# An attention denominator's reciprocal as a power on GpSimd, its product with the numerator on VectorE

### What does this kernel compute?

```python
rkv = x @ W_rkv + b_rkv
r, k, v = split(rkv, 3)
r = sigmoid(r); k = exp(k); kv = k * v
# u1, u2: scans along the 512 tokens, u[t] = lam * u[t-1] + kv[t] (or k[t])
x = (u1 + gamma * kv) / (u2 + gamma * k + 1e-06) * r
out = x @ W_o + b_o
```

### What does the change do?

den_r is raised to the power -1 by GpSimd's tensor_tensor with a column of minus ones, broadcast along the 512 columns, directly after den_r is made. The product num * inv moves from GpSimd to VectorE, to the place where the reciprocal stood. The numerator's sum stays on GpSimd, ahead of the gathers of the iteration instead of behind them. Semaphores follow (num_summed is new). ScalarE scales the numerator's part (gamma_kv) ahead of normalise(i) instead of behind it, and the bound of the output scatters is held in one register.

```diff
--- before.py
+++ after.py
@@ -145,6 +145,7 @@
         wrkv = sb("wrkv", [D, 3 * P])
         wo = sb("wo", [P, D])
         den_eps = sb("den_eps", [P, 1])
+        minus_one = sb("minus_one", [P, 1])
         bo_row = sb("bo_row", [1, BT * D])
         bo_hi = sb("bo_hi", [1, BT * D], F32R)
         bo_lo = sb("bo_lo", [1, BT * D], F32R)
@@ -352,6 +353,7 @@
         num_ready = sem("num_ready")
         den_ready = sem("den_ready")
         inv_ready = sem("inv_ready")
+        num_summed = sem("num_summed")
         gate_ready = sem("gate_ready")
         att_done = sem("att_done")
         x1_ready = sem("x1_ready")
@@ -464,7 +466,9 @@
             step.mark(pool.iota(rank_code[:, :, :], [[-1, E], [0, TILES]], base=E, channel_multiplier=0, **low))
             step.mark(pool.iota(iota_j[:, :], [[0, 1]], base=0, channel_multiplier=1, **low))
             step.mark(pool.iota(offset[:, 0, :], [[REGION * P, E]], base=0, channel_multiplier=0, **low))
+            step.mark(pool.memset(minus_one[:, :], -1.0))
             step.after(step.mark(pool.memset(empty_row[:, :], 0.0)))
+            last_token = pool.to_reg(TOKENS - 1)
             pool.memset(empty_row[:, TOKEN:TOKEN + 1].bitcast(I32), TOKENS).then_inc(rows_filled, 1)
             for b in range(B):
 
@@ -502,7 +506,7 @@
                 pool.wait_ge(y_ready, SLOT_TILES + j + 1)
                 token = slot_rows2[:, j, TOKEN:TOKEN + 1].bitcast(I32)
                 pool.indirect_dma_start(out_rows, bass.IndirectOffsetOnAxis(ap=token, axis=0),
-                                        out_buf(j), None, bounds_check=TOKENS - 1,
+                                        out_buf(j), None, bounds_check=last_token,
                                         oob_is_err=False).then_inc(out_stored, 16)
 
             def denominator(b):
@@ -511,21 +515,17 @@
                 pool.wait_ge(ex_ready, b + 1)
                 step.after(step.mark(pool.tensor_tensor(den[:, :], u_k[:, b % 2, :], gk[:, b % 2, :], ALU.add)))
                 if b >= 2:
-                    pool.wait_ge(inv_ready, b - 1)
+                    pool.wait_ge(gate_ready, b - 1)
                 pool.tensor_tensor(den_r[:, b % 2, :], den[:, :], ex_r1[:, b % 2, :], ALU.mult).then_inc(den_ready, 1)
-
-            def gated(b):
-
-                if b < DVE_SUMS:
-                    pool.wait_ge(num_ready, b + 1)
-                else:
-                    pool.wait_ge(gkv_ready, b - DVE_SUMS + 1)
-                    pool.wait_ge(u_kv_ready, b + 1)
-                    step.after(step.mark(pool.tensor_tensor(num[:, b % 2, :], num[:, b % 2, :], u_kv[:, b % 2, :], ALU.add)))
-                pool.wait_ge(inv_ready, b + 1)
-                if b >= 2:
-                    pool.wait_ge(att_done, b - 1)
-                pool.tensor_tensor(gate_t[:, b % 2, :], num[:, b % 2, :], inv[:, b % 2, :], ALU.mult).then_inc(gate_ready, 1)
+                pool.wait_ge(den_ready, b + 1)
+                pool.tensor_tensor(inv[:, b % 2, :], den_r[:, b % 2, :], minus_one[:, :].to_broadcast([P, L]),
+                                   ALU.pow).then_inc(inv_ready, 1)
+
+            def num_sum(b):
+
+                pool.wait_ge(gkv_ready, b - DVE_SUMS + 1)
+                pool.wait_ge(u_kv_ready, b + 1)
+                pool.tensor_tensor(num[:, b % 2, :], num[:, b % 2, :], u_kv[:, b % 2, :], ALU.add).then_inc(num_summed, 1)
 
             pool.wait_ge(route_ready, 1)
             pool.wait_ge(xn_stored, 16 * B)
@@ -542,6 +542,8 @@
             for i in range(B + 2):
                 if 2 <= i < B + 2:
                     denominator(i - 2)
+                if DVE_SUMS + 2 <= i < B + 2:
+                    num_sum(i - 2)
                 if i + Y_AHEAD < B:
                     for t in range(BT * (i + Y_AHEAD), BT * (i + Y_AHEAD + 1)):
                         gather_y(t)
@@ -550,8 +552,6 @@
                     scatter_rows(0)
                 if i in (8, 9):
                     scatter_rows(i - 7)
-                if 2 <= i < B + 2:
-                    gated(i - 2)
             for b in range(3, B):
                 scatter_rows(b)
             for j in range(SLOT_TILES):
@@ -744,9 +744,9 @@
                 seed(ROW_GROUPS + i, rows[i % 2])
                 if i > 0:
                     normalise_ffn(i - 1)
-                normalise(i)
                 if DVE_SUMS + 2 <= i < B + 2:
                     gamma_kv(i - 2)
+                normalise(i)
                 if 1 <= i <= B:
                     keys(i - 1)
                 if i < B:
@@ -1167,8 +1167,8 @@
                 a = rows_2(r, a)
                 if s is not None:
                     dve.wait_ge(kv_ready, s + 1)
-                    if s >= 2:
-                        dve.wait_ge(gate_ready, s - 1)
+                    if s >= DVE_SUMS + 2:
+                        dve.wait_ge(num_summed, s - DVE_SUMS - 1)
                     v.tensor_tensor_scan(u_kv[:, s % 2, :], lam_row[:, :], kv[:, :], 0.0, ALU.mult, ALU.add).then_inc(u_kv_ready, 1)
                 a = rows_3(r, a)
                 next_moment()
@@ -1202,10 +1202,14 @@
                 next_moment()
                 rows_9(r, BT * (i - DEPTH) if i >= DEPTH else None, a)
                 if s is not None:
+                    dve.wait_ge(inv_ready, s + 1)
+                    if s >= DVE_SUMS:
+                        dve.wait_ge(num_summed, s - DVE_SUMS + 1)
+                    else:
+                        dve.wait_ge(num_ready, s + 1)
                     if s >= 2:
-                        dve.wait_ge(gate_ready, s - 1)
-                    dve.wait_ge(den_ready, s + 1)
-                    v.reciprocal(inv[:, s % 2, :], den_r[:, s % 2, :]).then_inc(inv_ready, 1)
+                        dve.wait_ge(att_done, s - 1)
+                    v.tensor_tensor(gate_t[:, s % 2, :], num[:, s % 2, :], inv[:, s % 2, :], ALU.mult).then_inc(gate_ready, 1)
                 if i < 3:
                     attention_moments(i + 1, range(BT))
                 if i == 5:
```

### What did one profiled run look like?

One profiled execution on the slowest core, in us unless ns is written; L12 is line 12 of the kernel. 1 busy time (PEld: TensorE's weight loads), 2 busy tenths in 40 slices (PEclk: granted clock), 3 DMA queues, 4 the chain that ended last, 5 costly groups with the idle time before them and its releaser, 6 DMA issues.

```text
span 352.8 us, 5604 instructions
## 1 busy us (share of the span) xinstructions
PE 244.1 (69%) x1269; PEld 185.0 (52%) x1269; DVE 238.4 (68%) x755; ACT 184.6 (52%) x490; POOL 199.3 (56%) x211
## 2 busy tenths in 40 slices
PE   4990586999999063745595475683465687989983
PEld 3990445988888021223353253362343476868862
DVE  4868933565655265999999998999836453546541
ACT  2577134877886034506338266343207385768761
POOL 6340074665660574786695467688761735546655
PEclk9999998999999787695876867855555989999995
DMA  7992011332342111001100000001133334211100
GB/s 201 292 295 86 0 45 39 84 86 74 83 87 72 53 52 37 20 12 30 31 4 26 2 1 33 9 25 35 43 101 85 117 104 129 80 39 39 46 24 10
DMA packets 27880, 23.20 MB, mean 66 GB/s; under 512 B 4538, under 2 KB 24137, under 8 KB 27848
## 3 DMA queue, kind: packets, MB, share of 16 engines
q1 hardware_dynamic: 23304, 13.71, 13.8%
q0 software_dynamic: 4544, 9.12, 9.3%
HBM read 13.04 MB, written 10.23 MB: 66 GB/s over the span
## 4 chain that ended last, share of the span: by engine, by line
PE 42%; DVE 31%; issue 9%; ACT 6%; DMA 4%; another core or an unknown queue 3%; POOL 3%; ACTq 0%; POOLq 0%; DVEq 0%
PE y_ps L1339 9%; PE up_ps L1312 6%; DVE down_raw L1208 5%; PE up_ps L1314 5%; PE up_ps L1313 5%; PE ht_ps L1328 4%; DVE rows_stats L772 3%; PE tr L1303 3%; DMA gathered<-xn_scratch,src_tok 2%; PE tr L1243 2%; POOL x_xn L496 2%; PE up_ps L1257 2%; DVE up_raw L1159 2%; PE up_ps L1394 2%
## 5 line engine op out<-in xcount | busy, mean ns | idle before, releaser
L480 POOL DMA_INDIRECT gathered<-xn_scratch,src_tok x39 | 37.0, 949 | 45.6 <-DVE src_tok L994 22.8
L1012 DVE TENSOR_TENSOR hid<-up_ps,silu 128x256 f32<-128x256 f32 x78 | 33.1, 424 | 43.7 <-ACT silu L626 20.5
L1339 PEld LDWEIGHTS y_ps<-down_half,ht 128*128 128x128 f32 x312 | 45.9, 197 | 14.5 <-issue 10.3
L1339 PE MATMUL y_ps<-down_half,ht 128*128 x312 | 50.2, 286 | 4.1 <-issue 2.2
L504 POOL DMA_INDIRECT out<-rows_mem,x_xn x36 | 35.4, 983 | 30.3 <-issue 15.8
L1312 PE MATMUL up_ps<-up_hi,xt_hi 128*128 x78 | 39.4, 505 | 10.0 <-DVE xt_lo L1003 7.5
L496 POOL DMA_INDIRECT x_xn<-y_scratch,pos_i x32 | 33.0, 1030 | 21.6 <-DMA y_scratch<-y_out 12.8
L618 ACT ACTIVATE xt_hi<-tr,cols 128x128 fp32r<-128x128 f32 x78 | 28.7, 369 | 30.1 <-PE tr L1303 28.2
L1003 DVE SCALAR_TENSOR_TENSOR xt_lo<-tr,cols,xt_hi 128x128 fp32r<-128x128 f32 x78 | 27.0, 347 | 24.4 <-ACT xt_hi L618 20.9
L491 POOL DMA_INDIRECT slot_scratch<-rows_mem,pos x32 | 32.6, 1020 | 18.0 <-DVE pos L898 9.1
L609 ACT ACTIVATE rows_log<-rows_arg 128x12 f32<-128x12 f32 x12 | 2.5, 212 | 68.9 <-DVE rows_arg L802 50.3
(11 more groups left out here) (224 smaller groups left out, 610.0 us busy)
## 6 DMA issues: line engine op xcount, KB each, us to landing
x_xn<-slot_scratch SPq DMA_DIRECT2D x39, 72.0 KB, 1.9
y_scratch<-y_out SPq DMA_DIRECT2D x13, 192.0 KB
x_xn<-in_L_attn_inputs SPq DMA_DIRECT2D x8, 256.0 KB, 4.6
up_raw<-in_L_ffn_up_w SPq DMA_DIRECT2D x1, 2048.0 KB, 9.3
xn_scratch<-x_xn SPq DMA_DIRECT2D x8, 256.0 KB, 3.6
slot_scratch<-empty_row SPq DMA_DIRECT2D x9, 72.0 KB, 3.0
gathered<-xn_scratch,src_tok POOLq DMA_INDIRECT x39
out<-rows_mem,x_xn POOLq DMA_INDIRECT x36
```

The source lines that it names most:

```text
L480: pool.indirect_dma_start(gathered[:, j % GATHER_BUFS, :], None, xn_dram, bass.IndirectOffsetOnAxis(ap=src_tok[:, j:j + 1], axis=0)).then_ ...
L1012: v.tensor_tensor(hid[:, n % HID_BUFS, :], up_ps[n % 2][:, 0:HID], silu[:, n % 2, :], ALU.mult).then_inc(hid_ready, 1)
L1339: last = mm(y_ps[n % 2][:, 0:D], ht[:, n % HT_BUFS, c * P:(c + 1) * P], down_half[:, at], start=c == 0, stop=c == 1)
```

### How fast was the old version?

| | before |
|---|---|
| time, median of 3 runs | 354.98 us (354.21 to 355.39) |
| the profiled execution: its time, its span | 354.53 us, 352.8 us |
| VectorE (DVE) busy over the span | 238.4 us, 68% |
| GpSimd (POOL) busy over the span | 199.3 us, 56% |
| from 130 to 250 us: VectorE, GpSimd, TensorE, ScalarE busy | 112.1, 83.4, 70.3, 53.1 us of 120 |
| granted TensorE clock, mean | 0.839 |

### Did it help?

| | before | after |
|---|---|---|
| time, median of 10 runs | 354.6 us (353.7 to 358.1) | 979.9 us (978.6 to 981.7) |
| profiled execution: time, span | 354.53, 352.8 us | 977.55, 975.8 us |
| GpSimd busy over the span | 199.3 us, 56% | 845.2 us, 87% |
| VectorE busy over the span | 238.4 us, 68% | 213.3 us, 22% |

The kernel takes 2.76 times as long as before (95% interval 2.753 to 2.769). Some executions run in a slower state of the chip, and a ratio given with an interval leaves them out, so it can differ a little from the ratio of two medians.

A forecast was written before the change was run, and what follows sets the result against it. The prediction took VectorE to bound the attention stage: 21 us saved there, less stops by GpSimd's longer work, left 8 to 15 us. Taking the low end because GpSimd's batch was also full, it forecast 346 us, range 335 to 380 us.

The forecast's parts named there:

- costs about what the reciprocal does, 3.3 us: Attention stage, GpSimd: the power assumed to take 3.3 us, so GpSimd's tile operations grow by 1.6 us a batch, 13 us in all.
- a long software routine: Way to a slower kernel: a power of 6.5 us on GpSimd, eight batches ending 26 us later, at 381 us; slower 0.38.
- break-even: Power price at which the gain vanishes: about 4.4 us if all it adds stops VectorE, somewhat higher if half does.
- A batch is as long as GpSimd's list of work: Attention stage: GpSimd's gathers, tile operations and power fill 13.9 us a batch, or 17.1 us with a 6.5 us power.
- the prediction's slower rival: Attention stage: with a power of 6.5 us GpSimd's batch becomes 17.1 us against 13.8, ending at 381 us; slower 0.38.
- The gain of 8 to 15 us: Attention stage: what is left of VectorE's 21 us after GpSimd's added time stops VectorE; the low end was taken.
- the 21 us that VectorE saves: Attention stage: reciprocal of 3.34 us replaced by a product of 0.67 us, saving 2.67 us a batch over eight batches.
- GpSimd and VectorE shut each other out: Attention stage: half to all of the 13 us added to GpSimd's tile operations would stop VectorE.
- The hoisted bound and the earlier scaling on ScalarE: Output scatters' bound held ready and numerator scaled earlier on ScalarE: estimated at less than 1 us.

### Why was the prediction wrong?

The main cause of the measured outcome is the price of the power on GpSimd: 82.1 us for a tile of 128 x 512, where the reciprocal on VectorE took 3.34 us. Eight powers are 657 us, they run one after the other on the engine that then bounds the stage, and a batch of the attention takes 91.6 us in place of 13.8. With nothing but the power exchanged for a product on GpSimd, the kernel took 357.5 us beside 360.0 of the kernel before on the same chip; with the power on half the columns it took 658.3 us; with the power on GpSimd as the only change, and the product of numerator and reciprocal left there too, it took 978.8 us.

Point by point:

- **The step that failed: the power "costs about what the reciprocal does, 3.3 us".** No row of the kernel before had a power, and the sum took the price of the same mathematics on another engine. It was 25 times too small. The prediction said that the price was open, and named a long software routine as the strongest way to a slower kernel, but sized it at 6.5 us, 13 times too small, and so the end of the range, 380 us, was 600 us short. The break-even that it worked out, a power of about 4.4 us, was the useful number: the real price lies far beyond it.
- **A batch is as long as GpSimd's list of work.** This was the mechanism of the prediction's slower rival, and it is what happened: 82.1 us of power and 9.5 us of the rest make the 91.6 us.
- **The gain of 8 to 15 us, out of the 21 us that VectorE saves.** The product did take 0.69 us in place of 3.34, near the 0.67 us that was taken, and VectorE's busy time over the execution fell from 238.4 to 220.2 us, by 18.2 of the 21 us. But with a product of 1.08 us in the power's place, the kernel gained about half a per cent, some 2 us of 360. So the net gain was over-sized too, and the change had little to win even at that price. The traces of the kernel before and of that kernel show two things. First, the batches came closer together, but by less than VectorE saved. Their sums with the attention's output (x_xn, L1192) start 13.6 us apart before and 12.7 us with the product, 1.0 us less, where VectorE saved 2.65 us a batch. VectorE's waits with the product, 130 to 250 us (us in total, times, longest), and a piece of the chain of waits (start us, us, what):

```profile
DVE x_xn L1192 <- PE ht_ps L1408: 5.1, 4, 2.7
DVE up_raw L1159 <- ACT up_raw L703: 5.1, 4, 1.7
```

```profile
173.70 1.25 ACT xa L723 x3
175.00 1.11 PE tr L1388 x4
176.12 0.85 PE tr L1247 x4
176.97 1.90 PE up_ps L1398 x2
...
182.43 1.10 PE ht_ps L1408 x8
```

  VectorE now waits for the attention's output product and for ScalarE's exponentials, 5.1 us each, where the kernel before had 1.1 us and none of these. The chain takes this way, from the normalised rows over transposes and projections to the output product, about 10 us long, in four of the batches, and in two in the kernel before. That this loop through ScalarE, TensorE and back to VectorE keeps part of the gain away is a reading of the trace; no run shortened it. Second, what the stage had won was lost again at its end. The last two of these sums in the kernel before, then the same two with the product and the line at which VectorE waits longest behind them (start us, us, what, wait before it):

```profile
240.59 0.69 DVE L1192 TENSOR_TENSOR x_xn<-x_xn,ht_ps 128x512 f32<-128x512 f32 x1
255.08 0.69 DVE L1192 TENSOR_TENSOR x_xn<-x_xn,ht_ps 128x512 f32<-128x512 f32 x1
```

```profile
234.02 0.69 DVE L1192 TENSOR_TENSOR x_xn<-x_xn,ht_ps 128x512 f32<-128x512 f32 x1 [1.49 <-PE ht_ps L1408]
...
254.18 0.69 DVE L1192 TENSOR_TENSOR x_xn<-x_xn,ht_ps 128x512 f32<-128x512 f32 x1 [3.88 <-issue]
...
261.95 0.17 DVE L785 TENSOR_SCALAR rows_mean<-rows_mean 128x8 f32<-128x8 f32 x1 [4.53 <-remote]
```

  With the product the seventh sum starts 6.6 us earlier than before, the eighth only 0.9 us, and the last line (at 259.92 us before) 2.0 us later. In between VectorE waits 3.3, 3.9 and 4.5 us, where the kernel before waits 0.95, 0 and 2.15 us. What these waits are for isn't shown, as the profile names no engine for them, and these are two single executions, with spans of 352.8 and 353.6 us.
- **"GpSimd and VectorE shut each other out".** Half to all of the power's extra time was counted as time in which VectorE stands still. Measured, a power of 82 us held VectorE up in its first 1.1 to 1.4 us alone (see the last section). So this part of the sum stood for a cost that is hardly there for the power, and it was too small to matter. For GpSimd's sums and products the hold-up is real.

The range left out the outcome because it was drawn around one price. With a price that no row shows, the honest range is far wider, or the forecast leans on the break-even: by the prediction's own sum a power of over about 4.4 us loses. No run located the break-even; since 1.08 us in the power's place won only some 2 us, it may well lie lower. The hoisted bound and the earlier scaling on ScalarE, put at less than 1 us together, were not tried alone.

### What carries over to other kernels?

Before work is moved to another engine, price the operation on that engine, at its number of columns, and not the mathematics: a reciprocal of 512 columns is 3.3 us on VectorE, and the same written as a power on GpSimd is 82 us, while GpSimd's sums and products of that size take 1.3 us. When the price isn't known, work out the break-even and set it against what the trace allows to be gained. What a busy engine saves isn't yet what the kernel saves: here 2.65 us a batch on VectorE brought the batches 1.0 us closer, and some 2 us to the whole. Exchanging the new operation for a cheap one of the same form, for the time alone, shows that limit in one run. When an idle gap has the releaser "issue" and is as long as another engine's operation, ask the profile who waited for that operation: here it named all eight waits, and from the waiting side only two.

### What did the runs show of the hardware?

A power of float32 by GpSimd's tensor_tensor, measured at 256 and 512 columns, costs 159 ns a column and 0.3 to 0.8 us besides. It costs the same on 64 and on 128 partitions (medians 82.28 and 82.13 us), and from 81.9 to 82.3 us for 512 columns over eight different batches. GpSimd's sum when nothing holds it up, 1.27 us for 512 columns, is 2.5 ns a column, so a power is worth some 64 sums. By the Trainium skill, "GPSIMD Engine Reference", section "4.1 Engine selection", elementwise additions, products and maxima on a tile belong on VectorE, with GpSimd about twice as slow for two inputs. The trace agrees for sums and products (1.27 us against 0.67 us); for the reciprocal as a power against VectorE's own it is 25 times.

Long as it is, the power shuts VectorE out only at its start. VectorE's timeline of the kernel after, around a power that runs from 235.76 to 318.04 us (start us, us), and below it one line of the kernel in which the power was the only change, where a power runs from 145.32 to 227.62 us:

```profile
236.48 0.68 DVE L797 TENSOR_SCALAR rows_arg<-rows_var 128x8 f32<-128x8 f32 x1
...
237.28 0.73 DVE L1181 SCALAR_TENSOR_TENSOR num<-kv,gamma,u_kv 128x512 f32<-128x512 f32 x1
```

```profile
148.00 0.69 DVE L1144 TENSOR_TENSOR x_xn<-x_xn 128x512 f32<-128x512 f32 x1
```

The first of these lines, a tiny operation that takes 0.16 us when nothing holds it up, took 0.68 us and ended 1.4 us after the power began. At each of the eight powers of the kernel after a tiny VectorE operation ends 1.1 or 1.4 us after the power's start. The operations of the other two lines, L1181 and L1144, read two tiles of 512 columns from SBUF in the midst of a power, and take 0.73 and 0.69 us, as without it. The Trainium skill, "SBUF — State Buffer", section "🔬 SBUF: two separate sides", has the shared ports of the two engines as a lock that whichever engine starts first keeps for the whole instruction. GpSimd's products agree with that: in the kernel before, one that ran from 196.07 to 198.29 us held an operation of eight columns on VectorE until 198.31 us, 1.17 us in place of 0.13 to 0.17. For the power the measurement differs, and it decides: VectorE was held up in its first 1.1 to 1.4 us and not in the 80 us behind them. Why it lets go so early isn't shown.
